# Mamba on one core: last maximum of dt between two scans, dt*u ahead of a product with C, convolved halves copied one step later

### What is the reference?

```python
xi, z = split(x @ W_in.T)
u = silu(causal_conv(xi, conv_w) + conv_b)
x_dbl = u @ W_x.T                       # dt's rank, Bs, Cs
dt = softplus(x_dbl[..., :dt_rank] @ W_dt.T + b_dt)
A = -exp(A_log)
def step(h, inp):
    dt_t, B_t, C_t, u_t = inp
    dA = exp(dt_t[..., None] * A)
    h = dA * h + (dt_t * u_t)[..., None] * B_t[:, None, :]
    return h, einsum('bdn,bn->bd', h, C_t)
y = scan(step) + u * D_skip
return y * silu(z) @ W_out.T
```

### What was edited?

In the pass, ScalarE's `prepare(1)` and `prepare(3)` (the copies of the two convolved halves from PSUM into u) move from steps 1 and 3 to steps 2 and 4, behind that step's first decay. VectorE's `prepare(14)` (the maximum that ends the second half of dt) moves from behind both scans of state 14 to between them. GpSimd's `prepare(14)` (the second half of dt*u) moves from behind the product of state 14 with C to ahead of it. The work itself is the same.

```diff
@@ ScalarE, tile
                                     decays(0, h, 1 - v, q + 1)
+                            if n in (2, 4):
+                                prepare(n - 1, it, v, q + 1)
                             if n % 2 == 0 and n:
                                 carry(n - 2, v, q)
...
                                 decays(1, 0, 1 - v, q + 1)
-                            prepare(n, it, v, q + 1)
+                            if n not in (1, 3):
+                                prepare(n, it, v, q + 1)
@@ VectorE, scan and tile
-                def scan(n, v, q):
+                def scan(n, v, q, it):
...
                                                      ALU.mult, ALU.add).then_inc(scan_done, 1)
+                        if n == 14 and h == 0:
+                            prepare(n, it, v, q + 1)
...
-                            scan(n, v, q)
+                            scan(n, v, q, it)
...
-                            prepare(n, it, v, q + 1)
+                            if n != 14:
+                                prepare(n, it, v, q + 1)
@@ GpSimd, tile
                             s = q * NS + n
+                            if n == 14:
+                                prepare(n, it, v, q + 1)
                             if n + 2 in SHARED:
...
                                                         [CH, HALVES, TILE]), ALU.mult).then_inc(seen_done, 1)
-                            prepare(n, it, v, q + 1)
+                            if n != 14:
+                                prepare(n, it, v, q + 1)
```

### Where does the old version spend its time?

One profiled execution on the slowest core, in us unless ns is written; L12 is line 12 of the kernel. 1 busy time (PEld: TensorE's weight loads), 2 busy tenths in 40 slices (PEclk: granted clock), 3 DMA queues, 4 the chain that ended last, 5 costly groups with the idle time before them and its releaser, 6 DMA issues. The chain is left out here.

```text
span 9388.6 us, 115465 instructions
## 1 busy us (share of the span) xinstructions
PE 7886.2 (84%) x26503; PEld 3659.6 (39%) x26503; DVE 7111.8 (76%) x9882; ACT 4767.3 (51%) x8521; POOL 5047.2 (54%) x3150
## 2 busy tenths in 40 slices
PE   4888888888888888886887999998878888888878
PEld 1333333333333333332333444443544444544435
DVE  3999999999999999995665888886127776577741
ACT  3555555555555555554005555555326555455551
POOL 0888888888888888882671000000006666366620
PEclk7999999999999999998998999999879999799989
DMA  2333333333333333332001000000420000100005
GB/s 84 90 94 90 92 94 93 93 93 94 91 91 92 94 93 94 93 90 60 0 0 54 1 10 10 1 1 3 144 76 11 9 9 7 46 9 9 9 3 179
DMA packets 288119, 541.07 MB, mean 58 GB/s; under 512 B 40234, under 2 KB 41846, under 8 KB 283158
## 3 DMA queue, kind: packets, MB, share of 16 engines
q1 hardware_dynamic: 287766, 537.41, 18.7%
HBM read 490.83 MB, written 46.47 MB: 57 GB/s over the span
## 5 line engine op out<-in xcount | busy, mean ns | idle before, releaser
L1071 POOL TENSOR_TENSOR m_seen<-m_state,m_c_wide 128x1024 f32<-128x1024 f32 x1024 | 2408.9, 2358 | 633.7 <-DVE m_state L984 574.3
L752 PE MATMUL m_y_ps<-m_seen,k_ident 128*128 128x512 f32 x4096 | 2126.5, 644 | 2.5 <-POOL m_seen L1071 2.5
L860 ACT ACTIVATE m_fade_ps<-m_dt,m_decay 128x512 f32<-128x512 f32 x2051 | 1396.1, 687 | 1207.2 <-DVE m_state L984 1206.4
L984 DVE TENSOR_TENSOR_SCAN m_state<-m_fade_ps,m_carried,m_driven 128x512 f32<-128x512 f32 x1536 | 1887.1, 1266 | 95.1 <-ACT m_fade_ps L860 95.1
L752 PEld LDWEIGHTS m_y_ps<-m_seen,k_ident 128*128 128x128 f32 x4096 | 816.9, 204 | 875.2 <-issue 771.3
L1530 ACT ACTIVATE at_weight<-at_score_ps,at_below 128x512 f32<-128x512 f32 x1024 | 704.0, 688 | 640.7 <-PE at_score_ps L1468 519.7
L959 DVE TENSOR_TENSOR m_driven<-m_dtu,m_b_ps 128x1024 f32<-128x1024 f32 x768 | 918.9, 1203 | 60.7 <-POOL m_dtu L1046 60.7
L741 PE MATMUL m_b_ps<-m_bc,m_pick 128*128 128x512 bf16 x770 | 310.5, 410 | 548.2 <-DVE m_driven L959 548.2
L1555 DVE TENSOR_TENSOR at_w_low<-at_weight,at_w_high 128x512 f16<-128x512 f32 x1024 | 731.8, 715 | 35.2
L984 DVE TENSOR_TENSOR_SCAN m_state<-m_fade_ps,m_carried,m_pooled 128x512 f32<-128x512 f32 x512 | 633.1, 1267 | 48.4 <-ACT m_fade_ps L860 45.7
L1063 POOL TENSOR_TENSOR m_pooled<-m_dtu,m_b_copy 128x1024 f32<-128x1024 f32 x256 | 603.0, 2355 | 26.5 <-DMA m_b_copy<-rows_dram 21.8
(11 more groups left out here) (509 smaller groups left out, 15012.0 us busy)
## 6 DMA issues: line engine op xcount, KB each, us to landing
m_c_wide<-rows_dram SPq DMA_DIRECT2D x1027, 256.0 KB, 3.3
m_b_copy<-rows_dram SPq DMA_DIRECT2D x257, 256.0 KB, 4.0
f2x_ring<-in_L_ffn_weight SPq DMA_DIRECT2D x32, 1024.0 KB, 5.9
f3x_ring<-in_L_ffn_weight SPq DMA_DIRECT2D x32, 1024.0 KB, 5.5
normed_dram<-ln_normed SPq DMA_DIRECT2D x97, 256.0 KB, 2.0
m_normed<-normed_dram SPq DMA_DIRECT2D x66, 256.0 KB, 3.5
k_x<-in_x SPq DMA_DIRECT2D x8, 1024.0 KB, 12.5
m_again<-normed_dram SPq DMA_DIRECT2D x32, 256.0 KB, 3.4
```

Of the source, the lines that this page charges most:

```text
L752: nc.tensor.matmul(y_ps[h][:], const.ident[:], seen[:, n % AHEAD, h, :], start=False, stop=(n == NS - 1)).then_inc(y_done, 1)
L860: nc.scalar.activation(fade_ps[k % BANKS][:], dt[v][:, h, :], ACT.Exp, scale=decay[:, h, n:n + 1]).then_inc(fade_done, 1)
L984: nc.vector.tensor_tensor_scan(state[:, n % AHEAD, h, :], fade_ps[(2 * n + h) % BANKS][:], source, carried[v][:, h, n:n + 1], ALU.mult, AL ...
L1071: nc.gpsimd.tensor_tensor(seen[:, n % AHEAD, :, :], state[:, n % AHEAD, :, :], c_wide[:, n % AHEAD, :].unsqueeze(1).to_broadcast([CH, HALV ...
```

### What were the times without the change?

| what | value |
|---|---|
| time, median of 3 runs | 9390.81 us (9390.21 to 9391.96) |
| profiled execution, its time | 9390.45 us |
| its span | 9388.6 us |
| VectorE busy, whole span | 7111.8 us (76%) |
| VectorE busy, 1900 to 2900 us | 923.60 of 1000 us |
| TensorE busy, 1900 to 2900 us | 820.33 us, granted clock 0.95 |
| GpSimd busy, 1900 to 2900 us | 834.45 us |
| ScalarE busy, 1900 to 2900 us | 574.58 us |

### What happened to the run time?

Slower: a run takes 1.0% more time than it did.

The kernel took 9486.67 us (9482.05 to 9493.89), before 9390.21 us (9387.71 to 9391.96; five runs each): ratio 1.0103, 95% interval 1.0091 to 1.0114. That is 96 us slower, 1.5 us in each of the 64 passes.

The account below looks back on a forecast made before the run. VectorE was taken to bound the Mamba stage. 64 x 0.85 = 54 us, up to 64 x 1.1 = 70 us, the copies adding nothing; 59 us was taken, giving 9332 us, range 9295 to 9352.

Parts of the forecast that it names:

- Moving the copies takes away VectorE's wait for a decay of state 5, and VectorE then only waits longer at state 7: State 5's second scan: 0.76 us wait goes, no gain expected; state 7's wait grows from 1.66 to about 2.4 us.
- The gain from the earlier maximum and the earlier dt*u, 0.85 us per pass: Border of two passes: VectorE's 0.94 us wait for dt*u goes, 0.1 us stays; 64 x 0.85 = 54 us.
- VectorE's own delay behind its last scan: Border of two passes: VectorE still waits for its own last scan, estimated at 0.1 us.
- moves along and isn't lengthened: Behind the border: TensorE's list follows the first product or the maximum, so VectorE's wait for y's sums grows no longer.
- The strongest way to the other side: State 14: maximum between scans holds second scan and GpSimd 0.66 us longer per pass, 42 us slower; slower had chance 0.03.
- The range: Whole kernel: 9295 to 9352 us; the lower end holds part of the copies' 0.76 us per pass coming through.

### Why was the prediction wrong?

The forecast was 9332 us (9295 to 9352); the kernel took 9486.67 us. The main cause: the moved copies let VectorE reach two three-column multiplications of `prepare(6)` just as GpSimd began a product, and each then stood until a GpSimd product was over, 2.3 and 2.4 us in place of 0.19 and 0.21, +3.98 us per pass (less some 2.1 us of waiting for decays that VectorE was spared). With their source in PSUM in place of SBUF, and the instructions of the full change in the same order, they lasted 0.2 us beside a running product and the kernel took 9385.18 us (its values are then others, as the columns hold decays); in one pass of the full change the first of the two, read from SBUF, began 1.47 us into a product and lasted 0.90 us, until that product was over; with the two of them one step later, behind state 7, and every other part of the change kept it took 9381.09 us; with the copies moved alone it took 9497.48 us.

- **Moving the copies takes away VectorE's wait for a decay of state 5, and VectorE then only waits longer at state 7.** This step failed. The wait of state 5 did go, and ScalarE's chain behind TensorE stayed put, as forecast. But VectorE didn't idle through the time it had won: it met the end of TensorE's gate projection at `prepare(6)`, lost there its lead on GpSimd (0.16 and 0.05 us for the two multiplications before), and came out after the decay of state 7 was ready, so that all waits for decays fell from 2.19 to 0.08 us per pass. The step had looked at the lists' order and the waits, not at what runs beside each instruction. Where the obstacle was taken away, its arithmetic held: with the copies alone moved and PSUM as the source of the two multiplications the kernel took 9388.93 us against 9388.82, so the 0.76 us of state 5's wait are worth nothing; and with the two multiplications one step later the wait of state 7 was 2.49 us in every pass, for a forecast of about 2.4.
- **The gain from the earlier maximum and the earlier dt*u, 0.85 us per pass.** The wait for dt*u (0.94 us at each border of two passes) did vanish, and dt*u did end early: in the kernel after, at 2037.94 + 1.27 = 2039.21 us at one border, with the scans running on to 2041.4. VectorE's own delay behind its last scan had been put at 0.1 us, without a row for it; it was 0 at one kind of border and 0.5 at the other. What failed is that the wait for the sums of y "moves along and isn't lengthened": with only the maximum and dt*u moved it grew from 1.20 to 1.86 us per pass and the kernel took 9384.92 us against 9388.82, no gain that is clear of the interval. TensorE's sums came late because its granted clock was down on the work ahead of them. At the borders that have an output projection, TensorE's sum ahead of that projection took 3.25 to 3.52 us at 20 of 27, where it had been 1.88 at 26 of 27 (in one such stretch the granted clock was 0.68, a mean of 2.4 and 1.2 GHz, where it had been 1.00); at one of the borders without, the sum and the convolution took 3.25 and 2.25 us in place of 2.88 and 1.88. With four added products in TensorE's idle time at every other border the clock was 1.00 in the two stretches looked at, and the same kernel took 9300.18 us.
- **The strongest way to the other side** (the maximum between the scans holds up GpSimd, 9433 us) had the sign of the result and not its cause: with the maximum and dt*u moved alone nothing is lost.
- **The range** was made from how much of two gains would come through. It held no case in which an instruction itself gets longer.

The Trainium skill has the rule, on the page "SBUF — State Buffer", section "Who interferes with whom": VectorE in a two-port mode and GpSimd share a pair of ports, whoever issues first has it for the whole instruction, the other fully blocks, and `tensor_scalar` is among the instructions that can enter such a mode. The traces agree: 3x3 elements took 2.33 us beside a product of 2.35 us. The Trainium skill's page "VectorE: DVE Perf Modes", section "Why PSUM operands drop a tier", says that the two-port mode needs both SBUF read ports. The trace agrees here too: with the source in PSUM the same instruction took 0.21 us.

### What carries over to other kernels?

Before VectorE is brought forward, look at what GpSimd runs at the new moment beside each VectorE instruction that copies or scales from SBUF to SBUF, however small: here three columns cost as much as GpSimd's whole product, a lead of less than 0.2 us decided it, and the loss shows in the mean durations of tiny groups and not among the waits. A wait taken away ahead of TensorE's work may also lengthen TensorE's idle time or shift where its clock is low (here the granted clock fell to 0.68 on the work that VectorE waited for, and 0.66 us per pass of a gain of 0.94 went back); check the granted clock of that stretch before counting the gain.

### What did the runs show that was not expected?

- The race was already lost now and then before: the second of the two three-column multiplications took up to 2.43 us (2.4 in 6 of 53 passes, median 0.21, mean 0.46 us), though its recorded start was 0.05 us ahead of GpSimd's in these passes as in the others. With only the maximum and dt*u moved it was never lost in that stretch (0.21 us each).
- Four products per pair of passes whose sums nobody reads took 85 us off the kernel with only the maximum and dt*u moved (9384.92 to 9300.18 us, 0.9%); that part of the change by itself had brought 4 us, which is within the noise. Without these products TensorE's clock had fallen at the border with the projection without a long pause ahead of it: at the one shown (2055.80 to 2061.20 us) the longest idle time just before was 2.48 us.
- At the borders where the loop starts its next turn, VectorE began its first product 0.5 us after its last scan, at the others at once. The wait for dt*u had covered this. That it is the loop's return is inferred from where it occurs and was not tried.
